# Attention weighting in column tiles of TensorE, with the softmax sums as separate matmuls and the division in batches on VectorE

### Which function is being tuned?

```python
def reference(x, q_w, k_w, v_w, o_w, o_b, unity_scale, W_r, W_k, W_v, mu_r, mu_k):
    xn = layernorm(x)                                  # x: (8, 4096, 1024)
    # attention, 16 heads of 64
    q, k, v = heads(xn @ q_w), heads(xn @ k_w), heads(xn @ v_w)
    q = q * sigmoid(unity_scale)
    scores = einsum('bhqd,bhkd->bhqk', q, k) / sqrt(64)
    allowed = (j % 4 == 0) | (abs(i - j) <= 8)
    attn = softmax(where(allowed, scores, -inf))
    a = merge(einsum('bhqk,bhkd->bhqd', attn, v)) @ o_w + o_b
    # channel mix
    prev = xn shifted by one token
    xr = mu_r * xn + (1 - mu_r) * prev
    xk = mu_k * xn + (1 - mu_k) * prev
    f = sigmoid(xr @ W_r.T) * (square(relu(xk @ W_k.T)) @ W_v.T)
    return x + a + f
```

### What was edited?

The values lose their ones (1024 columns in place of 1536). The two heads of a pair are weighed by two matmuls of 64 weight columns each, into partitions 0 to 63 and 64 to 127 of one bank (column tiles). The sums come from new matmuls with a constant block of ones as weights: four of 32 columns for each two key groups, into four strips of 32 partitions of bank 5, and eight small ones for the band. For 60 of the 64 pairs the sums are copied to a scratch in DRAM, gathered for four pairs at once into 128x32, inverted with one VectorE reciprocal, and spread back over the partitions by a broadcasting load; VectorE then scales four pairs in a row with one 128x512 multiplication each. The last four pairs take their sums with 64 columns and still divide on ScalarE, by one Ln and one Exp of the full width. In the last query tile the fills move: none in pairs 0 to 2, two in pairs 3 to 5, one in 6 and 7.

```diff
-    v_scr = nc.dram_tensor("v_scr", [CK, 1536], BF16, kind="Internal").ap()
+    v_scr = nc.dram_tensor("v_scr", [CK, 1024], BF16, kind="Internal").ap()
+    den_scr = nc.dram_tensor("den_scr", [NPAIR, 4, 512], F32, kind="Internal").ap()
+    rec_scr = nc.dram_tensor("rec_scr", [NPAIR // 4, 4, 2, 512], F32, kind="Internal").ap()
...
+    LAST = NPAIR - 4
...
-        return (None, None) if pr == 0 else (first, first + 1) if pr == 1 else (first + pr, None)
+        if pr < 3:
+            return None, None
+        return (first + 2 * pr - 6, first + 2 * pr - 5) if pr < 6 else (first + pr, None)
...
+        def store_sums(p):
+            sp.wait_ge(den_evac, p + 1)
+            sp.dma_start(out=den_scr[p], in_=den[p % 2][0:128:32, :]
+                         ).then_inc(den_st[p % 2], 16)
+        def gather_sums(b):
...
+            for par in range(2):
+                sp.dma_start(out=sums[b % 2][:, 32 * par:32 * par + 32],
+                             in_=den_scr[4 * b:4 * b + 4, 2 * par:2 * par + 2, :].rearrange(
+                                 "a h (c j) -> a (h c) j", c=16)).then_inc(sums_ld, 16)
+        def spread_inverse(b):
...
+            for h in range(2):
+                sp.dma_start(out=recb[64 * h:64 * h + 64, :].rearrange("p (a q) -> p a q", a=4),
+                             in_=rec_scr[b][:, h, :].partition_broadcast(64)).then_inc(recb_ld, 16)
...
         def take_weighed(p):
             v.wait_ge(av_ps, p + 1)
-            if p >= 1:
-                v.wait_ge(attn_done, 2 * p)
-            v.tensor_copy(ava, bank(4)).then_inc(av_evac, 1)
-            v.tensor_copy(avb, bank(5)).then_inc(av_evac, 1)
+            if p >= 6:
+                v.wait_ge(attn_done, p - 5)
+            v.tensor_copy(ua[p % 6], bank(4)).then_inc(av_evac, 1)
+            if p < LAST:
+                if p >= 2:
+                    v.wait_ge(den_st[p % 2], 16 * (p // 2))
+                v.tensor_copy(den[p % 2], bank(5)).then_inc(den_evac, 1)
...
-            v.tensor_mul(attnT[t % 2][0:64, c], ava[0:64, :], rec[0:64, :]).then_inc(attn_done, 1)
-            v.tensor_mul(attnT[t % 2][64:128, c], avb[64:128, :], rec[64:128, :]).then_inc(attn_done, 1)
+            v.tensor_mul(attnT[t % 2][:, c], ua[p % 6], factor).then_inc(attn_done, 1)
...
-            a.activation(lnd[0:64, :], ava[64:128, :], AF.Ln).then_inc(ln_done, 1)
-            a.activation(lnd[64:128, :], avb[0:64, :], AF.Ln).then_inc(ln_done, 1)
+            a.activation(lnd, bank(5), AF.Ln).then_inc(ln_done, 1)
...
-            if k == 2 and p >= 1:
+            if k == 1 and p > LAST:
                 divide(p - 1)
...
         def weigh(p, g):
             pr = p % 8
             for h in range(2):
-                inst = pe.matmul(bank(4 + h),
-                                 vs[:, g * 1536 + pr * 192 + 64 * h: g * 1536 + pr * 192 + 64 * h + 128],
+                inst = pe.matmul(bank(4)[64 * h:64 * h + 64, :],
+                                 vs[:, g * 1024 + pr * 128 + 64 * h: g * 1024 + pr * 128 + 64 * h + 64],
                                  pbuf[g % 4][:, h * 512:(h + 1) * 512],
                                  start=(g == 0), stop=(g == 7))
+        def add_up(p, g):
...
+            for par in range(2):
+                for h in range(2):
+                    moving = pbuf[(g + par) % 4][:, h * 512:(h + 1) * 512]
+                    if p < LAST:
+                        inst = pe.matmul(bank(5)[strip(h, par), :], ones[:, 0:32], moving,
+                                         start=(g == 0), stop=(g == 6))
+                    else:
+                        inst = pe.matmul(bank(5)[64 * h:64 * h + 64, :], ones[:], moving,
+                                         start=(g + par == 0), stop=(g + par == 7))
...
             for c in range(4):
                 for h in range(2):
-                    w = c * 1536 + pr * 192 + 64 * h
-                    pe.matmul(bank(4 + h).rearrange("p (f c g) -> p f c g", f=4, c=4)[:, :, c, :],
-                              bandv[t % 2][0:108, w:w + 128],
+                    w = c * 1024 + pr * 128 + 64 * h
+                    pe.matmul(by_chunk(bank(4)[64 * h:64 * h + 64, :])[:, :, c, :],
+                              bandv[t % 2][0:108, w:w + 64],
                               bpm[p % 2][0:108, h * 512 + c * 128: h * 512 + (c + 1) * 128],
                               start=False, stop=False)
+            for c in range(4):
+                for h in range(2):
+                    moving = bpm[p % 2][0:108, h * 512 + c * 128: h * 512 + (c + 1) * 128]
+                    rows = strip(h, c % 2) if p < LAST else slice(64 * h, 64 * h + 64)
+                    pe.matmul(by_chunk(bank(5)[rows, :])[:, :, c, :],
+                              ones[0:108, 0:32 if p < LAST else 64], moving, start=False, stop=False)
...
                 elif k >= 2:
                     pe.wait_ge(e_done, n + 1)
-                    inst = weigh(p, k - 1)
+                    weigh(p, k - 1)
+                    if k % 2 == 0:
+                        inst = add_up(p, k - 2)
```

More of the change, by code:

```diff
@@ L67, in build_nc @@
     kts = alloc("kts", 8 * 1024)
-    vs = alloc("vs", 8 * 1536)
-    B = alloc("B", 41504)
+    vs = alloc("vs", 8 * 1024)
+    B = alloc("B", 45056)
+    ones = alloc("ones", 64)
     obrep = alloc("obrep", D, F32)
@@ L90, in build_nc @@
     ktcst = B[:, 28672:31744]
[L91 to L94, removed]
+    vst = [B[:, 31744 + i * 1024: 31744 + (i + 1) * 1024] for i in range(3)]
+    xn = [B[:, 34816 + i * 1024: 34816 + (i + 1) * 1024] for i in range(2)]
+    krel = [B[:, 36864 + i * 512: 36864 + (i + 1) * 512] for i in range(2)]
+    xf3 = [B[:, 37888 + i * 1040: 37888 + (i + 1) * 1040] for i in range(2)]
     wq, wo = wk, wv
@@ L100, in build_nc @@
     qT = [xk, wfr[:, 0:4096]]
-    ava = wfr[:, 4096:5120].bitcast(F32)
-    avb = wfr[:, 5120:6144].bitcast(F32)
+    den = [wfr[:, 4096 + i * 1024: 4096 + (i + 1) * 1024].bitcast(F32) for i in range(2)]
     lnd = wfr[:, 6144:7168].bitcast(F32)
@@ L105, in build_nc @@
     attnT = [wfv[:, 0:4096], wfv[:, 4096:8192]]
-    bandv = [B[:, 0:6144], B[:, 6144:12288]]
+    bandv = [B[:, 0:4096], B[:, 4096:8192]]
+    recb = B[:, 8192:12288].bitcast(F32)
     xnq = xnT
@@ L109, in build_nc @@
     masks = ktcst
-    bandk = [B[:, 31744:31744 + 3328], B[:, 36352:36352 + 3328]]
+    bandk = [B[:, 31744:31744 + 3328], B[:, 34816 + 256: 34816 + 256 + 3328]]
+    ua = [B[:, 38400 + i * 1024: 38400 + (i + 1) * 1024].bitcast(F32) for i in range(6)]
+    sums = [B[:, 44544 + i * 256: 44672 + i * 256].bitcast(F32) for i in range(2)]
+    total = [B[:, 44672 + i * 256: 44736 + i * 256].bitcast(F32) for i in range(2)]
+    inverse = [B[:, 44736 + i * 256: 44800 + i * 256].bitcast(F32) for i in range(2)]
     ps = es.enter_context(nc.psum_tensor("ps", [128, 4096], F32))
@@ L142, in build_nc @@
     s_ps, e_done, band_masked = sem("s_ps"), sem("e_done"), sem("band_masked")
-    av_ps, av_evac, ln_done, rec_done, attn_done = (sem("av_ps"), sem("av_evac"), sem("ln_done"),
-                                                    sem("rec_done"), sem("attn_done"))
+    av_ps, av_evac, den_evac = sem("av_ps"), sem("av_evac"), sem("den_evac")
+    den_st = [sem(f"den_st{i}") for i in range(2)]
+    sums_ld, sums_added, inverted = sem("sums_ld"), sem("sums_added"), sem("inverted")
+    inv_st, recb_ld = sem("inv_st"), sem("recb_ld")
+    ln_done, rec_done, attn_done = sem("ln_done"), sem("rec_done"), sem("attn_done")
     y2_ld = [sem(f"y2_ld{i}") for i in range(4)]
@@ L236, in load_band @@
                 v0, v1 = max(vlo, 0), min(vlo + 108, CK)
-                sp.dma_start(out=bandv[t % 2][v0 - vlo: v1 - vlo, c * 1536:(c + 1) * 1536],
+                sp.dma_start(out=bandv[t % 2][v0 - vlo: v1 - vlo, c * 1024:(c + 1) * 1024],
                              in_=v_scr[v0:v1, :]).then_inc(bv_ld[t % 2], 16)
@@ L252, in sync_program, with load_rows @@
             sp.wait_ge(y_st[i], 16 * 2 * NT)
-        for t in range(NT):
-            if t + 1 < NT:
+        def load_rows(t):
+            for f in range(4):
+                if t >= 1:
+                    sp.wait_ge(o_st[f], 16 * t)
+                r = 4 * t + f
+                sp.dma_start(out=yio[f], in_=y_scr[r * 128:(r + 1) * 128, :]).then_inc(y2_ld[f], 16)
+        def store_sums(p):
[3 more added lines that the diff above has]
+        def gather_sums(b):
+            for i in range(2):
+                sp.wait_ge(den_st[i], 32 * (b + 1))
+            if b >= 2:
+                sp.wait_ge(sums_added, b - 1)
+            for par in range(2):
[3 more added lines that the diff above has]
+        def spread_inverse(b):
+            sp.wait_ge(inverted, b + 1)
+            sp.dma_start(out=rec_scr[b].rearrange("a h (c j) -> (a h c) j", c=16),
+                         in_=inverse[b % 2]).then_inc(inv_st, 16)
+            sp.wait_ge(inv_st, 16 * (b + 1))
+            if b >= 1:
+                sp.wait_ge(attn_done, 4 * b)
+            for h in range(2):
```

(105 more changed lines are left out.)

### What did one profiled run look like?

One profiled execution on the slowest core, in us unless ns is written; L12 is line 12 of the kernel. 1 busy time (PEld: TensorE's weight loads), 2 busy tenths in 40 slices (PEclk: granted clock), 3 DMA queues, 4 the chain that ended last, 5 costly groups with the idle time before them and its releaser, 6 DMA issues.

```text
span 1410.7 us, 20647 instructions; the slowest of 8 cores (1400.1 to 1410.7 us)
## 1 busy us (share of the span) xinstructions
PE 1302.8 (92%) x6912; PEld 524.2 (37%) x6912; DVE 635.8 (45%) x965; ACT 877.1 (62%) x1168; POOL 147.2 (10%) x151
## 2 busy tenths in 40 slices
PE   1939999999999999975899999999999999999995
PEld 1414444444444444432233333333333333333332
DVE  3513838383838383423244333444433344443342
ACT  0402424242424242410799999999999999999991
POOL 2101212222222121111000000000000000000000
PEclk9969999999999999997999999999999999999998
DMA  9973434343433332891304114132141221402202
GB/s 182 199 167 120 146 119 147 125 141 120 146 118 147 120 146 76 190 199 64 92 1 136 46 46 137 45 119 79 46 137 46 88 80 61 150 16 90 75 33 88
DMA packets 49035, 151.08 MB, mean 107 GB/s; under 512 B 4404, under 2 KB 12596, under 8 KB 46888
## 3 DMA queue, kind: packets, MB, share of 16 engines
q1 hardware_dynamic: 27832, 77.41, 18.6%
q0 software_dynamic: 21104, 72.36, 17.4%
HBM read 106.76 MB, written 57.67 MB: 117 GB/s over the span
## 4 chain that ended last, share of the span: by engine, by line
PE 68%; ACT 18%; DMA 5%; issue 5%; another core or an unknown queue 2%; DVE 1%; POOL 1%; ACTq 0%; SPq 0%; DVEq 0%; POOLq 0%
PE ps L593 36%; ACT W L573 13%; PE ps L704 11%; PE ps L696 7%; PE ps L654 5%; PE ps L665 5%; DMA B<-x 3%; ACT W L570 2%; ACT W L556 1%; ACT W L555 1%; DMA v_scr<-B 1%; PE ps L584 1%; DMA y_scr<-B 1%; PE ps L689 1%
## 5 line engine op out<-in xcount | busy, mean ns | idle before, releaser
L573 ACT ACTIVATE W<-ps 128x1024 bf16<-128x1024 f32 x512 | 502.0, 1026 | 14.9 <-PE ps L696 7.1
L593 PE MATMUL ps<-W,B 128*128 128x512 bf16 x1536 | 337.1, 380 | 15.5 <-DVE B L437 15.5
L704 PE MATMUL ps<-W,vs 128*128 128x512 bf16 x1024 | 309.8, 384 | 1.5 <-ACT W L573 1.5
L593 PE MATMUL ps<-B,W 128*128 128x512 bf16 x1024 | 230.6, 384 | 2.8 <-DVE B L362 1.6
L593 PEld LDWEIGHTS ps<-W,B 128*128 128x128 bf16 x1536 | 150.0, 98 | 196.6 <-issue 19.8
L459 DVE COPY W<-ps 128x512 f32<-128x512 f32 x64 | 44.3, 692 | 381.8 <-PE ps L704 381.8
L654 PE MATMUL ps<-B,W 128*128 128x512 bf16 x512 | 151.1, 388 | 10.3 <-DVE B L437 7.4
L665 PE MATMUL ps<-W 128*128 128x512 bf16 x512 | 151.2, 385 | 5.3 <-DVE W L467 5.3
L593 PEld LDWEIGHTS ps<-B,W 128*128 128x128 bf16 x1024 | 100.7, 99 | 123.7 <-issue 9.1
L549 ACT ACTIVATE B<-ps 128x512 f32<-128x512 f32 x64 | 38.2, 597 | 169.8 <-PE ps L593 142.5
L437 DVE TENSOR_TENSOR B<-B,ps 128x512 f32<-128x512 f32 x64 | 43.9, 686 | 175.4 <-POOL B L283 108.3
(11 more groups left out here) (68 smaller groups left out, 1021.0 us busy)
## 6 DMA issues: line engine op xcount, KB each, us to landing
B<-x SPq DMA_DIRECT2D x64, 512.0 KB, 6.8
y_scr<-B POOLq DMA_DIRECT2D x32, 512.0 KB, 3.2
B<-y_scr SPq DMA_DIRECT2D x32, 512.0 KB, 13.6
out<-B POOLq DMA_DIRECT2D x32, 512.0 KB, 3.0
B<-v_scr SPq DMA_DIRECT2D x30, 324.0 KB
v_scr<-B POOLq DMA_DIRECT2D x24, 384.0 KB, 3.1
xnT_scr<-B POOLq DMA_DIRECT2D x8, 1024.0 KB, 5.3
B<-xnT_scr SPq DMA_DIRECT2D x8, 1024.0 KB, 5.3
```

The source lines that it names most:

```text
L573: a.activation(pbuf[g % 4], src, AF.Exp).then_inc(e_done, 1)
L593: inst = pe.matmul(bank(group_bank(n)), weights(i), moving(i), start=(i == 0), stop=(i == 7))
L704: inst = pe.matmul(bank(4 + h), vs[:, g * 1536 + pr * 192 + 64 * h: g * 1536 + pr * 192 + 64 * h + 128], pbuf[g % 4][:, h * 512:(h + 1) * ...
```

### How fast was the old version?

| what | before |
|---|---|
| time, median of 3 | 1411.68 us |
| profiled execution: time, span of the slowest core | 1412.34 us, 1410.7 us |
| TensorE matmul busy, whole span | 1302.8 us (92%) |
| ScalarE busy, VectorE busy, whole span | 877.1 us, 635.8 us |
| 700 to 1370 us: TensorE, ScalarE, VectorE busy | 659.77, 644.01, 271.43 us of 670 |
| weighing matmuls (L704), 128x512 | 1024, 309.8 us busy |
| exps (L573), 128x1024 | 512, 502.0 us busy |
| chain that ended last | PE 68%, ACT 18% |

### What was expected?

It took TensorE to bound the six full tiles and ScalarE the tiles with few fills. Its terms summed as 1412 + 29 - 8 - 2 = 1431 us; it predicted 1430 us, range 1350 to 1480, slower 0.58.

### Did it help?

Run time went up by 3.0%.

The kernel takes 1453.4 us (median) after the change against 1411.92 us before, a ratio of 1.030 with a 95% interval of 1.0279 to 1.032: slower by 41.5 us. Some medians here include one run in which one die ran slower (1558.01 us was one after the change); the ratios are of the other runs alone, whose medians lie at most 0.7 us lower.

What follows compares the result with a forecast made beforehand.

Steps and rivals of the forecast that it cites:

- the six full query tiles: 48 pairs bound by TensorE: net about +0.6 us a pair, +29 us in all.
- the first tile: ScalarE falls from 10.30 to about 8.4 us, TensorE needs some 9.3: -1 us a pair, 8 times, -8 us.
- changes of array layout: Full pairs: about 14 more column-layout changes at 0.1 us add 1.4 to 1.7 us, against streaming 1.0 us lower.
- the trip through scratch: Sums sent through DRAM for inversion: several pairs of slack, off the path, so no time was added.
- Last tile: Last query tile: light pairs gain, the three pairs with two fills lose; -2 us together.
- the case of free changes: Column-layout changes cost nothing: full pairs fall 1.0 us, the rest up to 1.7, kernel near 1346 us; chance of faster 0.38.

### Why was the prediction wrong in size, and right in direction?

The prediction said 1430 us (1350 to 1480), 18 us slower than before; measured were 1453.4, 41.5 us slower. It put +29 us on the six full query tiles, -8 on the first tile, -2 on the last, and nothing on the trip of the sums through DRAM.

**Main cause, as forecast: changes of array layout.** In the full tiles TensorE is the bound, and each change of its array layout (64-row tiles, full array, two column tiles of 64, four of 32) costs about 0.11 us, as much as one half of a stream of 512 columns. The new order has 32 changes in a full pair where the old one had 18. It saves 0.22 us eight times and 0.2 for the band, and adds about 1.0 us for the sums, so streaming falls by some 1.0 us; 14 changes at 0.11 to 0.12 us give back 1.5 to 1.7. A full pair went from 11.22 to 11.90 us, and the 48 intervals of the full tiles cost 30.1 us; the forecast was 29. That it is the changes and not the column tiles is shown by the run that weighs two groups in a row: the same matmuls, 4 changes fewer in a pair, 11.41 us a pair and 1427.04 us in all. The Trainium skill (TensorEngine Tiling, Key Properties) says that changing the tiling mode drains TensorE. This case's traces agree in so far as each change has a price, 0.11 us between two column layouts as well as between rows and the full array. They do not show that it is a drain. They also show the weight load of a block after a change starting with its matmul (1008.49 and 1008.50 us), while without a change it starts 0.21 us ahead (1382.19 and 1382.40), and a load takes 93 to 109 ns; so the price may as well be a load that cannot run ahead. No run separates the two.

**The failed step: the trip through scratch was called off the path, with several pairs of slack.** The slack was there by time, not by the order of SyncE's queue. In the first tile the wait for the last query fill, which comes there only ahead of pair 7, stood before the spreading of the first reciprocals, which VectorE wanted at pair 6. The trip of 12.9 us began only when that fill was done, when it should have been over, and TensorE stood 16.29 us: one interval of 27.11 us instead of 9.73, and a slower clock in the next. With that one load moved behind, the first tile took 19.3 us less and the kernel 1432.71 us, 20.7 less. That this is about the whole gap between forecast and measurement is chance: the other misses below nearly cancel.

**Last tile, mis-sized: -2 us forecast, +7.6 measured.** The pairs without fills did gain (8.8 us instead of 10.3), but one interval was 17.11 us: ScalarE's Exp for pair 61 waited for a count of scalings that only the batch of four completed, 14 us after pair 60 had been scaled out of the buffer. With a second buffer and without this wait the interval was 10.16 us and the kernel took 1446.87 us, 6.5 us less. The tile would still have gained nothing: its seven intervals took 73.33 us then against 72.65 before, as the pairs with two fills took 11.6 to 12.2 us.

**First tile without its stall, mis-sized: -8 us forecast, -3.3 measured.** With the stall taken out, the tile's eight intervals took 79.86 us against 83.19. A pair took 9.73 us, not 9.3. ScalarE, without the division, needs 8.34 us of a pair for its exps, and waits another 1.39 us in each pair for the scores behind the block of eight fill matmuls; TensorE waits for exps later in the pair. Fewer layout changes did not help here (9.77 us), so the sum of TensorE's work was the wrong measure for these pairs.

**Left out of the sum: two gains, -9.9 and -3.2 us.** Attention starts 9.9 us earlier on the slowest core, 6.9 on the average of the eight. The kernel before with narrower value stores and loads alone gained 8.1 and 6.4 us there and took 1403.84 us against 1409.56. A likely way, read from the chain and not tested: the stores and loads between the halves share the DMA engines with the last loads of x, which were on the chain (the first took 13.89 us there before, 9.82 with narrower values). At the end, the last pair's copy, division and scaling take 2.2 us instead of 5.0: Ln reads PSUM directly, without waiting for a copy, and Ln and the scaling are one instruction each in place of two.

In sum 30.1 + 19.3 (the stall and its slow clock) - 3.3 + 7.6 - 9.9 - 3.2 = 40.6 us, the difference of the spans. Against the forecast's terms of +19, the stall is 19.3 too many, the last tile 9.6, the first 4.7 and the full tiles 1.1, and the gains left out are 13.1 the other way: 21.6. Dividing elsewhere bought nothing in the full tiles, since ScalarE was not what held them. Two readings of the prediction were loose without moving its result: 11.31 us for a full pair, which is an exception among intervals of 11.22, and 1346 us for the case of free changes, which its terms (1.0 us in 48 pairs, up to 1.7 in 16) would put as low as 1337.

### What carries over to other kernels?

Count the changes of array layout in TensorE's program order beside the streamed columns: here one change costs as much as half a matmul of 512 columns. The column tiles saved 1.0 us of streaming in a pair, so by these prices, as an estimate, they pay only while they add fewer than some eight or nine changes; with 14 more a pair lost 0.68 us, with 10 more it still lost 0.19, and no run here had fewer. For each new DMA in a queue that also has waits, check for the first and the last round of the loop, where schedules differ, that no wait ahead of it depends on work that comes after its consumer. A batch saves instructions but makes a burst, and it changes the order in which work is finished: a wait on a count of finished work then holds longer than the buffer behind it is in use.

### What did the runs show of the hardware that was not expected?

- A change between 64-column and 32-column tiles, with all 128 rows in both, costs the same as one between row tiles and the full array. In the last four pairs of the kernel after, whose sums take 64 columns like the weighing, two weighing matmuls take 0.24 us to the next start instead of 0.33. The timeline there (PEld is the weight load):

```profile
1382.16 0.41 PE L773 MATMUL ps<-W,vs 128*64 128x512 bf16 x2
1382.19 0.33 PEld L797 LDWEIGHTS ps<-W,ones 128*64 128x64 bf16 x4
1382.40 0.60 PE L797 MATMUL ps<-W,ones 128*64 128x512 bf16 x4
```

- Within one layout, column-tiled matmuls showed no visible price for their weight loads. The Trainium skill (TensorEngine Tiling, Gotcha 2) has Fast Weight Load off in column tiling; the trace fits it, as a load of 64 columns is recorded at 106 ns where one of 128 columns of the full array takes 98. Yet in the run that weighs two groups in a row, the second pair of tiles added 0.22 us, the streaming of 512 columns alone.
- After the pauses of 16.29 and 4.39 us the matmuls of 512 columns are recorded at 0.61 to 0.64 us instead of 0.39 to 0.41 for about the next 8.5 and 5.9 us. The granted clock was 0.50 from 753.6 to 762 us and 0.51 from 1405 to 1411, the lower of its two levels (1.2 GHz), and 1.00 before the first pause and after the second stretch.
